# Local attention: the maxima of four heads and 256 queries in one unit of eight tile products

## The diff under test

A unit of maxima now covers the four heads of a group and 256 queries. Its bank is read as two blocks of 128 queries, four heads and 64 keys: 512 columns. The mask product has 512 columns, its operand repeated over the heads (and, in the second half of a sequence, over the blocks) by a stride of zero. Then for each of the two blocks there are four products: each has 32 queries as its stationary operand and 64 keys of each of the four heads (256 columns) as its moving one, and writes 32 partitions of the bank, at column tile 0, 32, 64 or 96 of the array. Of the first block of a sequence the first product has only 32 keys per head. The unit is issued at even positions only; parts and odd positions return at once. Of the first heads of a group comes the half with queries 0 to 255, two positions later the other half. DVE takes eight maxima per partition out of a bank in one instruction. A sequence has 8 units, the stage 128. The mask has 2 x 64 columns instead of 4 x 160, and POOL builds it by eight selections over 32 partitions each and one more memset instead of three selections. Nothing else moves.

```diff
--- before.py
+++ after.py
@@ -27,7 +27,7 @@
 XC = D + 1
 E = 8
 WIN = 32
-KB = P + WIN
+KB = 2 * WIN
 POS = 16
 WS = 64.0
 LN_EPS = 1e-5
@@ -108,7 +108,7 @@
         ident = sb("ident", [P, P])
         ident16 = sb("ident16", [P, P], F16)
         identb = sb("identb", [P, P], BF16)
-        maskq = sb("maskq", [P, NT, KB], BF16)
+        maskq = sb("maskq", [P, 2, KB], BF16)
         maskd = sb("maskd", [P, P], BF16)
         maskp = sb("maskp", [P, WIN], BF16)
         mhalf = sb("mhalf", [P, 2, NT])
@@ -316,7 +316,7 @@
             return f * NBLK + b + 1
 
         def maxes(a, m, p):
-            return (m * POS + p) * 2 if a == 0 else SEQS * POS * 2 + (m * POS + p) * HG
+            return (m * POS + p) // 2 if a == 0 else SEQS * POS // 2 + (m * POS + p) * HG
 
         def exps(a, s, p):
             return (s * NG + p // HG) * (HG + 1) + p % HG if a == 0 else SEQS * NG * (HG + 1) + (s * POS + p) * HG
@@ -700,6 +700,8 @@
                     free[b] = (s_next, n)
 
                 def maxima(m, p, part):
+                    if not full and (part or p % 2):
+                        return
                     if p == 0 and part == 0:
                         pe.wait_ge(s_q3, 64 * nth(a, m))
                     if p % (POS // 2) == 0 and part == 0:
@@ -712,13 +714,20 @@
                         mm(PS[:, MX0 + u % NMX], q3[r, m % 2, g, qt * P:(qt + 1) * P], strip(a, m, g * HG + part)[r],
                            start=True, stop=True).then_inc(s_ms, 1)
                         return
-                    o = PS[:, MX0 + u % NMX, 0:2 * KB]
-                    mm(o, identb[:], flat(maskq[:, 2 * part:2 * part + 2]), start=True, stop=False)
-                    for i in range(2):
-                        b = 2 * part + i
-                        lo = 0 if b else WIN
-                        ins = mm(o[:, i * KB + lo:(i + 1) * KB], q3[r, m % 2, p // HG, b * P:(b + 1) * P],
-                                 strip(a, m, p)[r, b * P - WIN + lo:(b + 1) * P], start=False, stop=i == 1)
+                    g, half = p // HG, p % HG // 2
+                    o = PS[:, MX0 + u % NMX].rearrange("p (b j k) -> p b j k", b=2, j=HG)
+                    if half:
+                        mask = maskq[:, 1].unsqueeze(1).broadcast_to([P, 2 * HG, KB])
+                    else:
+                        mask = maskq[:].unsqueeze(2).broadcast_to([P, 2, HG, KB])
+                    mm(PS[:, MX0 + u % NMX], identb[:], mask, start=True, stop=False)
+                    for b in range(2):
+                        for i in range(P // WIN):
+                            at = (2 * half + b) * P + i * WIN
+                            lo = 0 if at else WIN
+                            ins = mm(o[ST * i:ST * (i + 1), b, :, lo:KB], q3[r, m % 2, g, at:at + WIN],
+                                     (kzf if a else kzw)[r, (m * NG + g) % KR, :, at - WIN + lo:at + WIN], start=False,
+                                     stop=b == 1, tile_position=(0, ST * i))
                     ins.then_inc(s_ms, 1)
 
                 def scores(s, p, part):
@@ -1153,9 +1162,10 @@
                     for k in range(XSR):
                         pool.wait_ge(s_scat[c][k], scattered(SEQS - 1, k))
                 step(g.memset(maskq[:], 0.0))
-                keep(maskq[:], ALU.is_ge, NEG, -1, [[0, NT], [1, KB]], -1)
-                keep(maskq[:], ALU.is_ge, NEG, WIN, [[0, NT], [-1, KB]], 1)
-                keep(maskq[:, 0], ALU.is_ge, NEG, -WIN, [[1, KB]], 0)
+                for i in range(P // WIN):
+                    keep(maskq[ST * i:ST * (i + 1)], ALU.is_ge, NEG, -1, [[0, 2], [1, KB]], -1)
+                    keep(maskq[ST * i:ST * (i + 1)], ALU.is_ge, NEG, WIN, [[0, 2], [-1, KB]], 1)
+                step(g.memset(maskq[0:WIN, 0, 0:WIN], NEG))
                 step(g.memset(maskd[:], 0.0))
                 keep(maskd[:], ALU.is_ge, NEG, 0, [[1, P]], -1)
                 keep(maskd[:], ALU.is_ge, NEG, WIN - 1, [[-1, P]], 1)
@@ -1646,6 +1656,8 @@
                 full, fc, fr = a == 1, 2 * a, 2 * a + 1
 
                 def maxima(m, p, part):
+                    if not full and p % 2:
+                        return
                     u = maxes(a, m, p) + part
                     v.wait_ge(s_ms, u + 1)
                     if full:
@@ -1654,9 +1666,11 @@
                             vec.tensor_reduce(mxs[:, m % 2, p % NT, QROWS + col:QROWS + col + 1], PS[:, MX0 + u % NMX], AX, ALU.max)\
                                .then_inc(s_mx, 1)
                     else:
+                        g, half = p // HG, p % HG // 2
                         with nc.allow_low_precision(reason="shift of a softmax, in f16 where it enters the scores"):
-                            vec.tensor_reduce(mxs[:, m % 2, 2 * part:2 * part + 2, QROWS + p], PS[:, MX0 + u % NMX, 0:2 * KB]
-                                              .rearrange("p (b k) -> p b k", k=KB), AX, ALU.max).then_inc(s_mx, 1)
+                            vec.tensor_reduce(mxs[:, m % 2, 2 * half:2 * half + 2, QROWS + g * HG:QROWS + (g + 1) * HG],
+                                              PS[:, MX0 + u % NMX].rearrange("p (b j k) -> p b j k", b=2, j=HG), AX, ALU.max)\
+                               .then_inc(s_mx, 1)
 
                 def normed(s, gq):
                     v.wait_ge(s_ot, group(a, s, gq))
@@ -1757,7 +1771,7 @@
                                 maxima(*ahead(t, p), part)
                         hook(t if p else t - 1, (p - 1) % POS)
                         if valid(ahead(t, p)[0]):
-                            for part in range(HG // 2 if full else 1, HG if full else 2):
+                            for part in range(HG // 2 if full else 1, HG if full else 1):
                                 maxima(*ahead(t, p), part)
                         late(t if p else t - 1, (p - 1) % POS)
```

## The computation

```
x = x + 0.5 * _L0_ffn_ref(_layernorm(x), ...)        # mixture of experts, 2 of 8
x = x + _L0_attn_ref(_layernorm(x), ...)             # local attention, window 32
x = x + 0.5 * _L0_ffn_ref(_layernorm(x), ...)
x = x + 0.5 * _L1_ffn_ref(_layernorm(x), ...)
x = x + _L1_attn_ref(_layernorm(x), ...)             # full attention over blocks of 128 columns
x = x + 0.5 * _L1_ffn_ref(_layernorm(x), ...)

# in _L0_attn_ref:
scores = einsum('bhqd,bhkd->bhqk', Q, K) / sqrt(8)
allowed = (col <= row) & (row - col < 32)
scores = where(allowed, scores, -inf)
attn = softmax(scores)
out = einsum('bhqk,bhkd->bhqd', attn, V) @ Wo.T + bo
```

## Where the time went without the edit

| | us |
|---|---|
| median of 3 runs | 2966.3 |
| lowest and highest | 2964.46 and 2972.68 |
| span of the profiled execution | 3206.8 |
| first unit of maxima starts, last one starts (same execution) | 440.9 and 1065.4 |

### Profiler output for the unedited kernel

One profiled execution on the slowest core, in us unless ns is written; L12 is line 12 of the kernel. 1 busy time (PEld: TensorE's weight loads), 2 busy tenths in 40 slices (PEclk: granted clock), 3 DMA queues, 4 the chain that ended last, 5 costly groups with the idle time before them and its releaser, 6 DMA issues.

```text
span 3206.8 us, 74414 instructions
## 1 busy us (share of the span) xinstructions
PE 2461.8 (77%) x24646; PEld 1580.8 (49%) x24646; DVE 2183.2 (68%) x6265; ACT 1621.6 (51%) x3370; POOL 1506.0 (47%) x1644
## 2 busy tenths in 40 slices
PE   2378859888989587723779579999999999958881
PEld 1266636666667466612668423333333333327770
DVE  3476757666666355566877578888888888836665
ACT  1245624444445255402457437666667667636660
POOL 4752054555443456556420364565566561135551
PEclk9989979899889689955889779999999999979995
DMA  7133222222222133232322111111111111012225
GB/s 162 55 93 105 87 83 65 68 68 70 58 63 62 36 104 107 72 93 83 91 86 83 51 57 47 37 45 51 38 45 51 38 41 42 13 44 73 71 73 167
DMA packets 250055, 222.86 MB, mean 69 GB/s; under 512 B 67078, under 2 KB 230668, under 8 KB 249164
## 3 DMA queue, kind: packets, MB, share of 16 engines
q1 hardware_dynamic: 216028, 148.82, 17.0%
q0 software_dynamic: 33664, 69.27, 7.1%
HBM read 114.00 MB, written 107.53 MB: 69 GB/s over the span
## 4 chain that ended last, share of the span: by engine, by line
PE 51%; DVE 14%; issue 12%; ACT 8%; another core or an unknown queue 6%; DMA 3%; SPq 3%; POOL 2%; ACTq 1%; DVEq 0%; POOLq 0%
PE PS L567 8%; PE PS L764 7%; PE PS L571 6%; PE PS L733 5%; PE PS L712 5%; PE PS L660 4%; ACT arena L913 3%; DVE mxs L1654 3%; ACT arena L970 2%; DVE xr L1346 2%; PE PS L716 2%; PE PS L782 2%; PE PS L720 2%; PE PS L741 2%
## 5 line engine op out<-in xcount | busy, mean ns | idle before, releaser
L1031 ACT ACTIVATE arena<-PS 128x512 f32<-128x512 f32 (+1 forms) x1344 | 702.8, 587 | 345.8 <-PE PS L733 175.5
L1174 POOL DMA_INDIRECT slot_inputs<-xs,slots x512 | 509.6, 995 | 545.8 <-PE PS L733 224.7
L1654 DVE TENSOR_REDUCE mxs<-PS 128x1 f16<-128x512 f32 x1024 | 651.4, 686 | 121.9 <-PE PS L712 111.9
L1248 POOL DMA_INDIRECT G<-block_outputs,places x256 | 252.9, 988 | 565.9 <-DMA block_outputs<-arena 292.4
L913 ACT ACTIVATE arena<-PS 128x256 f16<-128x256 f32 (+2 forms) x586 | 255.9, 442 | 375.2 <-remote 144.9
L712 PE MATMUL PS<-w,q 96*128 96x512 f16 x1024 | 402.2, 395 | 38.0 <-DVE mxs L1654 36.4
L1183 POOL DMA_INDIRECT choice_outputs<-arena x284 | 301.2, 1061 | 238.5 <-DVE arena L1567 88.1
L733 PE MATMUL PS<-q,w 100*128 100x512 f16 x1024 | 394.7, 388 | 18.4 <-ACT arena L1031 15.4
L1658 DVE TENSOR_REDUCE mxs<-PS 128x2 f16<-128x320 f32 x512 | 241.8, 492 | 211.4 <-PE PS L720 201.1
L571 PE MATMUL PS<-ident,arena 128*128 128x128 f32 x1084 | 212.8, 300 | 149.9 <-DMA arena<-slot_inputs 62.7
L1567 DVE TENSOR_TENSOR arena<-PS,arena 128x256 f16<-128x256 f32 x284 | 120.0, 422 | 281.2 <-ACT arena L913 258.1
(11 more groups left out here) (216 smaller groups left out, 4387.8 us busy)
## 6 DMA issues: line engine op xcount, KB each, us to landing
arena<-slot_inputs SPq DMA_DIRECT2D x284, 129.0 KB
block_outputs<-arena SPq DMA_DIRECT2D x142, 128.0 KB
qk_parts<-qk SPq DMA_DIRECT2D x64, 256.0 KB
G<-choice_outputs SPq DMA_DIRECT2D x64, 256.0 KB
q<-qk_parts SPq DMA_DIRECT2D x128, 96.0 KB
slot_inputs<-xs,slots POOLq DMA_INDIRECT x512
qk_parts<-qk SPq DMA_DIRECT2D x64, 128.0 KB
W<-qk_parts SPq DMA_DIRECT2D x128, 48.0 KB
```

Source lines behind the costliest of these rows:

```text
L1031: activate(pT[:, u % PTR, 0:n], PS[:, SC0 + u % NSC[a], 0:n], ACT.Exp, scale=SCALE).then_inc(s_pe, 1)
L1174: g.indirect_dma_start(Xs, bass.IndirectOffsetOnAxis(ap=slots[:, s, c, k:k + 1], axis=0), xs[:, n % XSR, c if f % 2 else 0, k], None).then ...
L1654: vec.tensor_reduce(mxs[:, m % 2, p % NT, QROWS + col:QROWS + col + 1], PS[:, MX0 + u % NMX], AX, ALU.max)\
```

## Expected

The prediction took PE to bound the stage. Units saving 57.6 us became 63 at clock 0.91, other terms cancelled or counted zero; 62 us carried to the median gave 2966.3 - 62 = 2904 us, range 2880 to 2946.

## Measured

The kernel now needs 1.8% less time.

The changed kernel takes 2914.1 us (median of 4 runs, 2910.8 to 2922.7); the kernel before, in the same comparison, 2966.6. The ratio is 0.982 with a 95% interval from 0.9803 to 0.9836, which is 52.5 us less. The forecast was 2904, with a range from 2880 to 2946.

A forecast was written before the change was run, and what follows sets the result against it.

The forecast's parts named there:

- The unit: PE's work per unit of maxima: 0.63 us after, replacing four units of 1.08 us; 57.6 us saved at 2.4 GHz.
- the way into the tiles and out: PE's passages between whole-array products and column tiles in a unit: 0.09 us in and 0.10 us back.
- Position 3: Its unit goes, so max_rows waits longer for ACT's copy: 0.27 us per sequence, 4.3 us lost.
- turn_out: Its wait for ACT at positions 6, 10 and 14 is covered by 0.09 us more, 48 times: 4.3 us gained.
- Rivals 2 and 4: L728's tile products run serially or loads show, 2996 or 3007 (6%); PE not limiting, no change (5% together with clock).
- Rival 3: More of the stage at 1.2 GHz: each further 10% costs 31 us, 20% takes the gain; 5% together with idle PE.
- the rule weighed in the prediction: Skill's rule that loads overlap matmuls only on other row groups; eight exposed loads would make the change cost 41 us.
- The granted clock of the stage is 0.91: Scaling of PE's saving in the maxima stage by the profile's clock: 57.6 us at 2.4 GHz becomes 63 us.
- The strips: PE reaches the next sequence's strips 1.44 us earlier; up to 22 us could be lost, 0 taken.
- Rival 1: The query and key strips become PE's wait: price up to 22 us, time 2926, chance 11%.
- DVE, "off the path, and I take nothing for it": DVE's reductions of maxima fall from 252 us to 88; no gain counted.
- The row called "issue": Ten PE waits of 1.0 us in front of units, 10.2 us: 0 to 10 us of gain possible, 0 taken.

The follow-up runs named there:

- two more changes of mode: Changed kernel with each unit's mask product in two halves of 256 columns, each followed by its four tile products: 2931.0 us, ratio 0.9859.
- one tile instead of four: Changed kernel with all four products of a unit's first block sent to column tile 0: 2933.1 us, ratio 0.9884.
- the second profile: The kernel before, unchanged, profiled again because the first profile, which the prediction read, had a span 240 us above the median: 2969.3 us.
- the kernel before with short reductions: The kernel before with DVE's maxima reading only every fourth key: 2957.9 us, ratio 0.996.
- DVE loaded again: Changed kernel with each of the 128 reductions of maxima done twice: 2936.9 us, ratio 0.9876.
- the strips first: Changed kernel with SP issuing query strips and first half of key strips before the values' window copies: 2898.9 us, ratio 0.9776.
- the runs on order and on one tile: Changed kernel with each tile's two products issued consecutively: 2927.1 us, ratio 0.983; with the first block's four products on tile 0: 2933.1 us, ratio 0.9884.
- the second unit of a pair: From the changed kernel with both units of a group at one position, two mask products then sixteen tile products: 2871.8 us, ratio 0.9682.

## Looking back

### Why the prediction was right, and where it was not

**What held.** PE ends this stage, and what a unit costs is the distance of starts. The unit came out at 0.64 us for 0.63, the way into the tiles and out at 0.22 for 0.19 (two more changes of mode), the tiles side by side (the starts, and one tile instead of four). The units alone are worth 56.3 us against 57.6. Position 3 lost 4 us for 4.3, turn_out gained 4.9 for 4.3; that these two cancel held. POOL and ACT stayed as they were, the other stages within some 3 us. Rivals 2 and 4 fell: the starts speak against the one, and against the other that PE idles for 28.3 us of the stretch after and for 26.5 before. Rival 3 fell but for a small rest: the stage is at 0.99 instead of 1.00, some 2.6 us.

The trace against the rule weighed in the prediction: 1024 loads of the new form stand in the execution, least, median and most in ns:

```profile
L728 PEld LDWEIGHTS PS<-W,q x1024: 92/95/115, 417.7 to 890.4; 96*32 96x32 f16 x171
```

Eight loads of 0.095 us are 0.76, and the eight products with the way out take 0.33: the loads lie beside each other and beside products that use the same rows. The Trainium skill ("TensorE: Matmul & The Clock Gate", Part 3, The mechanism), by which that needs other row groups, does not hold for column tiles here. Its page "TensorEngine Tiling (Array Packing)", Tiling Modes, Key Properties, says that different tiles load and multiply in parallel, and that a change of mode drains the engine; with both the traces agree, the first by 0.32 us more for three products put on one tile, the second by 0.22 us for a way in and out.

**What failed, by the prediction's own steps.** The forecast was 2904 and the runs gave 2914: 62 us of gain forecast, 52.5 measured. The mechanism was right; three terms of the sum were mis-sized, two of them too favourable and one not favourable enough. That they partly cancel, and the time came out so near the forecast, is luck.

1. "The granted clock of the stage is 0.91, so in the stage's own time it is 57.6 / 0.91 = 63 us." In the second profile the stage runs at 1.00. The prediction saw that the span stood 240 us above the median ("no view says in which stage") and still took the clock of that execution for the kernel's: 5.4 us too much.
2. The strips, "by how much no row says ... I take 0": 8.1 us, in eight sequences. Rival 1 came true in part, at a third of its 22 us. PE now arrives 1.44 us earlier at a transfer that was issued 2.5 to 4.4 us ahead of the unit in the kernel before, and 2.0 to 3.2 us ahead of it here.
3. DVE, "off the path, and I take nothing for it": 6.7 us of max_rows' waiting went, and the kernel before with short reductions puts a relief of DVE at 8.5 us in the stretch. The view of the earlier trace rows had a row for it that the prediction did not name:

```profile
PE PS L800 <- DVE mxs L1658: 1.8, 5, 0.6
PE PS L788 <- issue: 18.1, 41, 0.5
```

The prediction spoke of the unit's row alone (0.4 us); the second line belongs to the row called "issue", below. DVE idles for 120 us of the stretch in the second profile and still is late 14 times: a share does not say when a given result comes. DVE loaded again shows the same from the other side (17 us).

The errors together: -5.4 and -8.1 against +6.7, and -1.3 us from the unit, leave some 8 of the 10 us. The rest is within the interval.

**The row called "issue".** The prediction left ten waits of 1.0 us in front of units without a cause and let them stand, and it passed over a larger row of the same name, the 18.1 us of L788 in 41 places, where it called PE's waits small. The second profile has neither, so both belonged to the execution of the first; their cause stays open. In the changed kernel the rows of that name in front of units are the strips, as the strips first shows.

### What to carry to other kernels

Before a number is taken from a profile, put its span beside the median of the timed runs and the clock of the stage beside another stage's; where they do not fit, profile again before scaling by that clock, or take the term at full speed and widen the range. An engine with a third of its time idle can still be late at single places: go through every row of the bound engine's waits that names it, not only those of the line that changes. And price a saving on the bound engine at each thing that it meets earlier: here the strips, met before with little to spare, took a seventh of the gain, and a wait of 0.17 us cost 0.34.

### What the runs showed of the hardware that was not expected

- The order in which products of several column tiles are issued does not matter for these products of 256 columns: two in a row on one tile, 0.65 us a unit, against 0.64. A product that waited for its tile did not hold up those issued behind it for other tiles (starts in the runs on order and on one tile).
- Eight loads into four column tiles start within 0.03 us and are not seen in a unit of 0.64 us.
- A wait on PE of 0.17 to 0.69 us, as the page counts it, cost 0.17 us more than the page says, from start to start.
- One way into 128x32 column tiles and out again costs 0.22 us (with one more product and load), and the second unit of a pair saves 0.20 of it.
- 3.4 us at 1.2 GHz made a sequence of 30.1 us 1.55 us longer, twice (the strips first).
- Of work added to PE's units (28 and 41 us) a little over half showed as time (16 and 23 us in the stretch), since PE then waits less for ACT and for strips.
